# Attention with routed experts: another way to the first score, routing in other pieces, and blocks begun behind the last score

**Trace summary.** How to read it: one execution, slowest core, us unless ns; L and a number is a source line. 1 busy time by engine, 2 the same in 40 slices (tenths; PEclk the granted TensorE clock), 3 DMA queues, 4 the chain that set the end, 5 groups by cost and what they waited for, 6 DMA issues and landing times.

```text
span 461.0 us, 10470 instructions
## 1 busy us (share of the span) xinstructions
PE 400.1 (87%) x3147; PEld 289.1 (63%) x3147; DVE 311.4 (68%) x831; ACT 303.9 (66%) x682; POOL 267.1 (58%) x425
## 2 busy tenths in 40 slices
PE   2489999899999999999999879984998999999550
PEld 1256677566666667666767545652796899999420
DVE  2666777677777877778778676877666655554354
ACT  4545877777887878878778645782566566666222
POOL 8745453656577896497785335757174634343343
PEclk9997999999999999999999968996798999999966
DMA  4388655974627622313313300013021221111143
GB/s 120 101 228 244 230 173 147 250 229 154 190 79 179 194 82 51 115 46 70 102 61 70 102 15 32 25 43 75 19 61 51 65 60 42 45 51 37 33 161 91
DMA packets 40810, 47.54 MB, mean 103 GB/s; under 512 B 5923, under 2 KB 33954, under 8 KB 40754
## 3 DMA queue, kind: packets, MB, share of 16 engines
q1 hardware_dynamic: 38452, 42.64, 32.9%
q0 software_dynamic: 2304, 4.24, 2.8%
HBM read 24.10 MB, written 23.22 MB: 103 GB/s over the span
## 4 chain that ended last, share of the span: by engine, by line
PE 56%; POOL 15%; DVE 13%; issue 6%; DMA 4%; SPq 4%; ACT 2%; POOLq 0%; ACTq 0%; DVEq 0%
PE bank L586 10%; PE bank L550 9%; PE bank L608 8%; PE bank L456 4%; PE bank L486 4%; DVE negmax L1162 4%; PE bank L491 3%; PE bank L470 3%; PE bank L528 3%; PE bank L453 2%; PE bank L568 2%; PE bank L458 2%; PE bank L624 1%; POOL parts L1395 1%; DMA qk_parts<-parts 1%
## 5 line engine op out<-in xcount | busy, mean ns | idle before, releaser
L1162 DVE TENSOR_REDUCE negmax<-bank 128x2 f32<-128x512 f32 x256 | 169.7, 686 | 68.0 <-PE bank L550 67.8
L816 ACT ACTIVATE probs<-bank 128x512 f32<-128x512 f32 x256 | 145.1, 597 | 31.5 <-PE bank L586 29.9
L586 PE MATMUL bank<-qstack,kstack 128*128 128x256 f32 x512 | 123.9, 325 | 1.4 <-DVE negmax L1162 0.8
L550 PE MATMUL bank<-kstack,qstack 96*128 96x512 f32 x256 | 106.8, 423 | 9.8 <-DVE negmax L1162 6.4
L586 PEld LDWEIGHTS bank<-qstack,kstack 128*128 128x128 f32 x512 | 84.3, 194 | 39.3 <-ACT probs L816 20.0
L608 PE MATMUL bank<-probs,vones 128*18 128x256 f32 x1024 | 70.2, 393 | 0.7 <-ACT probs L816 0.7
L1320 POOL DMA_INDIRECT expert_out<-probs,qk x39 | 38.2, 981 | 49.7 <-DVE probs L1095 45.7
L550 PEld LDWEIGHTS bank<-kstack,qstack 96*128 96x128 f32 x256 | 50.1, 197 | 15.1 <-DVE negmax L1162 7.4
L608 PEld LDWEIGHTS bank<-probs,vones 128*18 128x18 f32 x1024 | 24.1, 99 | 30.1 <-issue 15.1
L747 ACT ACTIVATE probs<-bank 128x512 f32<-128x512 f32 x39 | 23.3, 598 | 27.5 <-PE bank L458 27.5
L801 ACT ACTIVATE qstack<-bank 32x128 fp32r<-32x128 f32 x128 | 34.2, 267 | 7.7 <-PE bank L568 6.0
(11 more groups left out here) (205 smaller groups left out, 742.1 us busy)
## 6 DMA issues: line engine op xcount, KB each, us to landing
slots<-rows SPq DMA_DIRECT2D x17, 520.0 KB, 4.8
qk_parts<-parts SPq DMA_DIRECT2D x16, 512.0 KB, 2.7
qstack<-qk_parts SPq DMA_DIRECT2D x48, 128.0 KB
kstack<-qk_parts SPq DMA_DIRECT2D x192, 32.0 KB
w_raw<-L_ffn_W SPq DMA_DIRECT2D x16, 256.0 KB, 4.7
w1h<-expert_out SPq DMA_DIRECT2D x4, 512.0 KB, 5.5
qstack<-slots SPq DMA_DIRECT2D x30, 65.0 KB, 1.9
out<-probs SPq DMA_DIRECT2D x4, 256.0 KB, 2.3
```

The lines of the kernel that those rows point to most:

```text
L550: nc.tensor.matmul(row_bank(mid, h)[:], q[0:BIAS_ROW, h // GH, i * P:i * P + P], k[0:BIAS_ROW, two:two + 2, :], start=True, stop=True).the ...
L586: mm = nc.tensor.matmul(st_bank[n % 3][:, i * SEQ:i * SEQ + SEQ], kstack[main % 3][:, head, i * P:i * P + P], qstack[main % 3][:, head // ...
L816: nc.scalar.activation(probs[:, n % NP].rearrange("p i t -> p (i t)"), st_bank[n % 3][:], ACT.Exp, scale=SCALE).then_inc(exp_done, 1)
L1162: nc.vector.tensor_reduce(negmax[mid % 2][:, two:two + 2, i], row_bank(mid, h)[:].rearrange("p (j t) -> p j t", j=2), AX.X, ALU.max, negat ...
```

**Old kernel.**

| what | value |
|---|---|
| median of 3 runs | 459.96 us (458.97 to 460.65) |
| the profiled execution's own time, its span | 462.82 us, 461.0 us |
| busy PE, PEld, DVE, ACT, POOL | 400.1, 289.1, 311.4, 303.9, 267.1 us |
| chain that ended last, by engine | PE 56%, POOL 15%, DVE 13%, issue 6%, DMA 4% |
| first score (L550) begins, the third to fifth begin | 24.28 us, 26.43 us |
| logits product (L653) of step 12, 13, 14, 15 begins | 255.27, 281.40, 298.17, 316.40 us |
| first block's bias product (L453) begins | 322.24 us |
| granted clock, mean | 0.944 |

**Task.**

```python
x = x + attn(layernorm(x))            # layer A, returns its input plus the attention
x = x + ffn(layernorm(x))             # layer B:
def ffn(x):
    q, k, v = rope(x @ Wq + bq), rope(x @ Wk + bk), x @ Wv + bv
    attn = softmax(q k^T / sqrt(8)); attn_out = (attn v) @ Wo + bo
    x1 = layernorm(x + attn_out) * g1 + be1
    gate_probs = softmax(x1 @ Wg + bg)
    topk_p, topk_i = top_k(gate_probs, 2); topk_p = topk_p / sum(topk_p)
    h = gelu(x1 @ W1[e] + b1[e]); y = h @ W2[e] + b2[e]
    return layernorm(x1 + sum(comb * y)) * g2 + be2
```

**Modification.** Way to the first score: VectorE, not GpSimd, clears the first key stack, and it also makes the split of task 0. GpSimd does the norms of tasks 0 and 1 ahead of the clearing of the filler rows. ScalarE issues the load of the head rows and the three loads of query rows of task 0. The two further key stacks are cleared, and their bias rows written, later. The filler stores begin at step 1, three a step, where they began at step -2, two a step.

Routing: the first choice is made on logits less their largest, with no exponential; the exponential is taken of the second choice's value alone, for the shares. For the first 8 tiles the running counts are made on GpSimd in doubling steps. The work stands in other slots, the block table is made in four phases (9, 17, 21, 39 blocks) where there were three, and each phase is cut into counts, rows and used. Rows are sent in groups that each have a semaphore of their own.

Behind the last score: the loads of the first blocks' rows and their transposes stand in slots 14 and 15 of step 15, the first block follows, and the last values, the norm and logits of task 14, and all of task 15's output side stand between blocks. The exponential of the third part stands behind block step 3; before, it stood ahead of block step 0. The first blocks' buffers and banks are others. The additions of be2 to x move from step 15 to block steps 13 to 16.

```diff
-PHASES = ((8, 9), (12, 17), (16, 39))
+PHASES = ((8, 9), (12, 17), (14, 21), (16, 39))
@@ SyncE
                         for slot, (part, _) in enumerate(slots):
+                            if load == 0:
+                                continue
...
-                    if s >= -2:
+                    if s >= 1:
...
-                        for i in range(fills, min(fills + 2, FILLS)):
+                        for i in range(fills, min(fills + 3, FILLS)):
@@ TensorE
-                            if s == TASKS - 2:
-                                pe.wait_ge(index_ready, 1)
...
-                            if h == 14: tail_x1()
-                            if h == 15: tail_logits()
+                            if h == 14 and s < TASKS - 1: tail_x1(tail)
+                            if h == 15 and s < TASKS - 1: tail_logits(tail)
...
+                        if s == TASKS - 3 and h == 8:
+                            count_spots(0)
                         if h == 11 and mid is not None:
+                            if s == TASKS - 3:
+                                pe.wait_ge(index_ready, 1)
                             max_rows(mid, 0)
-                        if s == TASKS - 3 and h == 12:
-                            count_spots(0)
-                        if s == TASKS - 1 and h == 7:
-                            count_spots(1)
+                        if s == TASKS - 1:
+                            if h == 9: count_spots(1)
+                            if h == 14:
+                                load_expert(0)
+                                turn_x(0)
+                            if h == 15: turn_x(1)
...
+                block_step(0)
                 values(tail, 3)
-                load_expert(0)
-                turn_x(0)
-                turn_x(1)
-                block_step(0)
+                tail_x1(TASKS - 2)
+                block_step(1)
+                tail_logits(TASKS - 2)
                 tail_zt()
@@ ScalarE
-                nc.scalar.activation(prob[:, tiles], cand[:, tiles], ACT.Exp).then_inc(gate_exp, 1)
+                nc.scalar.activation(share_2[:, tiles], second[:, tiles], ACT.Exp).then_inc(gate_exp, 1)
...
+                        if s == -2 and h == 0:
+                            act.wait_ge(set_k[0], 1)
+                            act.wait_ge(parts_out[0], 16)
+                            for slot, part in enumerate((0, 1, 0)):
+                                src = parts_dram[0, :, part, 0, :].rearrange("(g r) t -> r g t", g=GROUPS)
+                                act.dma_start(qstack[0][SLOT * slot:SLOT * slot + SLOT].bitcast(F32), src).then_inc(stack_in[0][0], 16)
...
+                unit_last(TASKS - 2)
+                block_step(0)
                 take_values(tail, 1)
+                tail_x1(TASKS - 2)
+                block_step(1)
+                block_step(2)
+                tail_z2()
+                block_step(3)
                 gate_exps(2)
@@ VectorE
+                def gate_first(part):
+                    link(nc.vector.scalar_tensor_tensor(picks[:, 0, tiles], cand[:, tiles], 0.0, ranks_of(tiles.stop - tiles.start), ALU.is_ge, ALU.mult))
+                    first_of_equals(picks[:, 0], tiles)
...
+                    def first_split():
+
+                        dve.wait_ge(qk_taken, 1)
+                        link(nc.vector.tensor_copy(parts[:, 0], qk[:]))
+                        nc.vector.tensor_tensor(parts[:, 1], qk[:], parts[:, 0].bitcast(F32), ALU.subtract).then_inc(split_ready, 1)
...
-                            if h == 1: gate_scores(0)
-                            if h == 3: gate_first(0)
-                            if h == 6: gate_second(0)
-                            if h == 9: gate_shares(0)
-                            if h == 13: gate_index(0)
+                            if h == 0: gate_scores(0)
+                            if h == 1: gate_first(0)
+                            if h == 2: gate_rest(0)
+                            if h == 4: gate_second(0)
+                            if h == 9: gate_index(0)
+                            if h == 11: gate_shares(0)
...
-                block_table(2)
+                table_counts(2)
                 block_step(9)
+                table_rows(2)
                 gate_index(3)
                 block_step(10)
+                table_used(2)
+                block_step(11)
+                table_counts(3)
+                block_step(12)
+                table_rows(3)
@@ GpSimd
-                nc.gpsimd.memset(kstack[0][0:BIAS_ROW].bitcast(F32).rearrange("p h t -> p (h t)"), 0.0).then_inc(set_k[0], 1)
...
+                def gate_sums():
+
+                    tiles = GATE_TILES[0]
+                    n = tiles.stop
+                    pool.wait_ge(gate_set, 1)
+                    pool.wait_ge(both_picked, TOP)
+                    link(nc.gpsimd.tensor_tensor(sel[:, tiles], picks[:, 0, tiles], picks[:, 1, tiles], ALU.add))
+                    link(nc.gpsimd.tensor_tensor(by_two[:, 2:2 + n], sel[:, tiles], sel_after[:, tiles], ALU.add))
+                    link(nc.gpsimd.tensor_tensor(by_four[:, 4:4 + n], by_two[:, 2:2 + n], by_two[:, 0:n], ALU.add))
+                    nc.gpsimd.tensor_tensor(earlier[:, 1:1 + n], by_four[:, 4:4 + n], by_four[:, 0:n], ALU.add).then_inc(picked, 1)
```

More of the change, by code:

```diff
@@ L238, in build @@
         ones_rows = flat(qstack[2])[:, 0:P]
-        hs = row_of(in_probs, 0, NX, FF)
+        hs = [flat(vones[i])[:, 0:FF] for i in range(NX)]
         xg = row_of(flat(qstack[2]).bitcast(F32), P, 6, ROW) + [flat(xn)[:, 0:ROW], xnT[:, 0:ROW]]
@@ L413, in count_spots @@
                         pe.wait_ge(route_in, 48)
-                        pe.wait_ge(mrow_taken, 2 * mid + 1)
+                        pe.wait_ge(mrow_taken, 2 * main + 2)
                     if part == 1:
-                        pe.wait_ge(max_taken, HEADS * TASKS)
+                        pe.wait_ge(mrow_taken, 2 * TASKS)
+                    if part == 2:
+                        pe.wait_ge(res_ready, TASKS)
                     if part == 3:
@@ L638, in tail_out, with tail_x1 @@
                         mm.then_inc(out_ready, 1)
-                    def tail_x1():
-                        if not layer(tail):
+                    def tail_x1(t):
+                        if not layer(t):
                             return
-                        pe.wait_ge(xh_ready, b_tasks(tail))
+                        pe.wait_ge(xh_ready, b_tasks(t))
                         for i in range(QT):
@@ L646, in tail_x1, with tail_logits @@
                         mm.then_inc(x1tr_ready, 1)
-                    def tail_logits():
-                        if not layer(tail):
+                    def tail_logits(t):
+                        if not layer(t):
                             return
-                        pe.wait_ge(x1_ready, b_tasks(tail))
+                        pe.wait_ge(x1_ready, b_tasks(t))
                         for i in range(QT):
@@ L882, in _ @@
                             max_rows(mid, 0)
-                        if s == TASKS - 3 and h == 3:
+                        if s == TASKS - 3 and h == 7:
                             gate_exps(0)
[L885 to L888, removed]
+                        if s == TASKS - 1:
+                            if h == 7: gate_exps(1)
+                            if h == 14: take_x(0)
+                            if h == 15: take_x(1)
+                    if s == -2:
+                        bias_rows(1)
                     if s == 4:
@@ L929, in link, with ranks_of, first_of_equals @@
                     dve.wait_ge(dve_step, chain[0])
+                both = [0]
+                def ranks_of(n):
+                    return rank[:].unsqueeze(1).broadcast_to([P, n, EXPERTS])
+                def first_of_equals(to, tiles):
+                    link(nc.vector.tensor_reduce(best[:, tiles], to[:, tiles], AX.X, ALU.max))
+                    nc.vector.tensor_tensor(to[:, tiles], to[:, tiles], spread(best, tiles), ALU.is_equal).then_inc(both_picked, 1)
+                    both[0] += 1
+                    dve.wait_ge(both_picked, both[0])
                 def gate_scores(part):
@@ L935, in gate_scores @@
                     if part == 0:
-                        dve.wait_ge(parts_out[(TASKS - 1) % 2], 16 * (TASKS // 2))
+                        dve.wait_ge(gate_set, 1)
                     link(nc.vector.tensor_reduce(best[:, tiles], logits[:, tiles], AX.X, ALU.max))
[L938 to L948, removed]
+                    link(nc.vector.tensor_tensor(cand[:, tiles], logits[:, tiles], spread(best, tiles), ALU.subtract))
@@ L950, in gate_first @@
                 def gate_first(part):
                     tiles = GATE_TILES[part]
[L953 to L962, removed]
@@ L963, in gate_first, with gate_rest @@
-                    pick(picks[:, 0], prob, tops[:, 0], tiles)
```

(138 more changed lines are left out.)

176 lines of the change are left out of this document (90 added, 86 removed).

**Predicted.** TensorE was taken to be busy nearly throughout between three places where the change acts. 4.7 + 6 + 5.8 + 1.5 + 4 - 2 = 20 us; with some left to new waits, 442 us, range 435 to 450.

**Effect.** The edit saved 1.6% of the run time.

The changed kernel takes 452.79 us (449.99 to 454.42, four runs) where the kernel before takes 460.05 us (458.97 to 460.65, four runs): a ratio of 0.984, interval 0.981 to 0.988. It is faster by 7.3 us, against 18 forecast. The two profiled executions lie 10.9 us apart, since that of before was a long one (462.82 us) and that of after a short one (451.95 us); the traces are therefore read for where time moves, and the medians for how much.

The account below looks back on a forecast made before the run.

Parts of the forecast that it names:

- the sum: Whole kernel: gains of 4.7, 6, 5.8, 1.5 and 4 us less 2 us, 20 us in all.
- the way to a slower kernel: From step 1: filler stores meet weight loads at DMA engines 0.86 busy; six steps lose 4 us each, about 464 us.
- What is won early is kept: Between the three places of the change: TensorE is busy nearly throughout, so early gains last; no size of its own.
- The first score 4.7 us sooner: Start: clearing and split on VectorE, filler clearing out of the way, three loads issued by ScalarE; 4.7 us won.
- Step 13 shorter by 6 us: Routing of the first eight tiles: some 3 us off VectorE and part of the clock loss, 6 us off the step.
- VectorE's wait for the last parts store: Step 13 routing: the wait for the last parts store remains; no size given.
- The first block sooner by the gap behind the last score: After the last scores: first block starts near 314.5, not 322.24; 2 us of work merely move, so 5.8 us won.
- 1.5 us of clock won back: Behind the last scores: 1.5 us of half clock won, beside the 5.8 us for the earlier first block.
- The exponential moved between the blocks: Inside the blocks: the exponential costs two table loads of 1.28 us, about 2 us back.
- The block table in pieces: Window from 349 to 364 us: splitting the block table removes most of the loss, 4 us.

**Why the prediction was wrong.**

The main cause of the measured outcome: two gains and one loss. The routing and the blocks begun behind the last score win 11 us (with them alone the kernel took 447.63 us against 458.76 for the kernel before). The new way to the first score wins about 3 us (with it added, and the filler stores left where they were, 444.88 us; the ranges of the two kernels overlap, their traces lie 3.5 us apart). The filler stores, moved from step -2 to step 1 and made three a step, cost about 8 us: moved alone they made the kernel before 8.7 us slower (467.44 against 458.76 us), and put back alone in the changed kernel they made it 7.9 us faster (444.88 against 452.79 us). The stores stand in SyncE's list ahead of the expert weights of step 2. GpSimd waits for those weights (8.36 us, 5.64 before) before it prepares the row maxima that TensorE needs, and the step takes 22.87 us where it took 17.65. With that one weight load issued ahead of the stores and the small loads, and nothing else moved, the kernel took 444.56 us, 8.2 us less than the 452.79 us of the change, and the stall was gone (16.42 us for the step).

Point by point:

- The step that failed: the sum put the move of the filler stores at nothing. Their meeting with the weight loads stood only outside the sum, as the way to a slower kernel, and slower had a chance of 0.03. The runs put it at 8 us. Where the sum had +4.7 us for the start, the start part with its stores cost 2 us on the kernel before (462.37 us against 460.31), and some 4 us in the changed kernel (11 us for routing and blocks alone, 7.3 for the whole). This is about two thirds of the distance between the sum of 20 us and the measured 7.3.
- "What is won early is kept", because TensorE is busy nearly throughout: this holds where the stores stay. With them at their old place the new start's lead was 3.3 us at step 2 and 3.5 us at step 3 and at the end. With them moved the lead over the kernel before was 5.7 us at step 2, 0.5 us at step 3 and -1.0 us at step 7. What a busy TensorE (18.66 of 20 us from 80 to 100 us in the trace of before) did not show was a load with no slack: GpSimd already waited 5.64 us for the step 2 weights, and the step already took 1.2 us more than its neighbours.
- The first score 4.7 us sooner: 3.9 us measured. By step 1 the lead was 5.8 us in the trace of the changed kernel, and 4.0 us with the start part on the kernel before. The direction and the rough size came out.
- The way to a slower kernel was six steps at 4 us, since the DMA engines are full. The two that collide were named rightly, the mechanism was not: it is one step of 5.2 us and one of 1.5 us, and the cause is when the load is issued and the wait on GpSimd. With the load moved the DMA engines were 0.96 busy from 75 to 80 us, and TensorE worked all 5 us of it.
- Step 13 shorter by 6 us: 4.8 us in the trace. It wins 7.1 us between slot 6 of steps 13 and 14, and loses 2.3 us ahead of that. VectorE's wait for the last parts store, said to remain, was 1.79 us and grew to 2.77, as four clearings on GpSimd now stand behind it.
- The first block sooner by the gap behind the last score (7.7 us, from 322.24 to 314.5), less 2 us of work only moved and 2 us for two table loads, and with 1.5 us of clock won back: 5.3 us in sum. Measured from slot 6 of step 14 to the sixth block: 3.6 us. The block itself came 7.9 us sooner over this stretch, near the 7.7. The 4.3 us that went back look like the 4 counted, but that is luck: 3.6 us went to the moved work and a wait of 1.35 us for the logits among it, and at most 0.7 us can be the table loads. The 1.5 us of clock do not show as a gain of their own, and no run isolates them. The lower clock does last less long: the windows of 4 us from 308 to 316 us have 0.66 and 0.50 and the next 0.99, where before those from 312 to 328 us had 0.72, 0.50, 0.50 and 0.58.
- The exponential moved between the blocks costs two table loads, 1.28 us each in this trace too. The Trainium skill, "ScalarE: Activation LUTs", section "What ACT_TABLE_LOAD costs", has about 1283 ns for the load, which agrees, and about 1380 ns of drain for every switch. Here the load starts 0.02 us after the instruction ahead of it has ended and the exponential 0.01 us after the load, so no such time stands on either side of it.
- The block table in pieces, 4 us: 3.4 us (a lead of 7.3 us at the sixth block, 10.7 us at the fourteenth).

The traces add up to 10.9 us and the medians to 7.3, so the sizes read from the traces cannot all hold in the medians; 3.6 us of them in all belong to the two executions that were traced.

Left open: why the weight load takes 5.7 to 6.1 us to land behind three filler stores and 4.2 to 4.3 us behind two, when the stores were issued some 13 us ahead of it. Three traces of each kind show that it does; no run isolates the reason.

**What to carry to other kernels.**

A load whose consumer already waits (here 5.64 us, at a cost of only 1.2 us) has no slack left: look for such loads before anything is put ahead of them, since a busy main engine does not show them. A list of DMA issues on one engine is a schedule of its own. Bulk stores that nobody waits for belong where that list is empty, or behind the next load that somebody needs, and one line moved there was worth more here (8.2 us) than the whole new start. A part that looks like tidying up has its price too and belongs in the sum: when a change has several parts, run each alone. Here one was worth 11 us, one about 3, and one cost 8.

**What the runs showed of the hardware.**

A stall of TensorE was paid more than once where the granted clock fell behind it. A step without a stall takes 16.4 us, 0.2 of them idle. At step 2 the changed kernel had 3.7 us of idle on top and took 6.5 us more; with the filler stores moved alone it was 4.3 us and 7.0 us, and with the start part alone 4.1 and 5.7: 1.4 to 1.8 times the idle time. The 5 us windows behind the first two were granted 0.56 and 0.50, the lower of the two levels for all or most of them; behind the third, which cost least for its length, it was 0.83. In the kernel before the same stall had 1.2 us of idle, the granted clock stayed at 1.00, and the step took 1.2 us more.

Kernels with the same start part can reach step 1 2 us apart. They are the changed kernel, the one with the single weight load moved and the kernel before with the start part alone, and the copy in slot 6 of step 1 stood at 56.17, 56.00 and 57.97 us; the granted clock from 35 to 40 us was 0.88, 0.87 and 0.61. What decides between the two no run shows, and each is one trace. A lead of 2 us at step 1 is therefore weak evidence.
